# Unread bfloat16 products in TensorE's gaps of a fused cross-attention and FP4 feed-forward layer, with an earlier bias load and a new order of the work

### What is the reference?

```python
def fp4_linear(x, w):                 # FP4 values, one scale for each block of 16 along the last dim
    return einsum('bsk,nk->bsn', fp4_quant_dequant(x), fp4_quant_dequant(w))

def xattn(memory, query, seq_mask, b):            # 8 heads, depth 64
    logits = einsum('bhqd,bhkd->bhqk', Q, K) + b[0]
    logits = logits + -1e+30 * (1.0 - mask)
    return einsum('bhqk,bhkd->bhqd', softmax(logits), V)

x = x + tanh(g_xattn[0]) * xattn(ctx_2048, layernorm(x), mask, b)
n = layernorm(x)
x = x + tanh(g_ffn[0]) * fp4_linear(silu(fp4_linear(n, w_gate)) * fp4_linear(n, w_up), w_down)
```

### What was edited?

The list of stages gets new durations for five TensorE stages and new steering constants, from which another `ORDER` follows. A new function, `kept_warm`, walks through that order up to the first down product with the same estimates and gives each TensorE stage a number of additional matmuls: 0.7 of the idle time estimated ahead of it, at 110 ns each, 24 at most. TensorE issues them ahead of the stage's wait: 128x128 by 128x256 in bfloat16, operands the bits of the identity, into the bank that later takes the down sums; nothing reads the products. Another 16 stand ahead of the wait for the keys and 20 ahead of the wait for the transposed keys. Of the small loads on ScalarE's queue, the bias (now to 33 partitions) and the mask come first, and the stage that makes the bias waits for these two alone; the two gates have a semaphore of their own.

```diff
-PACES, LATENCY, PATIENCE = (1900, 2100, 4500, 200, 7500), 280, 100
-URGENT = {'W': -10700, 'G': -4300, 'D': 14000, 'B': -4500, 'S': -2300, 'Z': -3000, 'X': 4500, 'H': 11200, 'A': -6000, 'E': 1500, 'Q': 3000}
+PACES, LATENCY, PATIENCE = (200, 2600, 4000, 18200, 10100), 280, 100
+URGENT = {'W': -80200, 'G': -29300, 'D': 77200, 'B': 39400, 'S': -27200, 'Z': 60500, 'X': 3100, 'H': 6100, 'A': -112600, 'E': 30800, 'Q': 30000, 'L': 22200, 'Y': 48400, 'P': 49800}
...
-        put("QT", t, "PE", 600, ("Q", t), ("SC", 2 * t - 1))
+        put("QT", t, "PE", 520, ("Q", t), ("SC", 2 * t - 1))
...
-            put("SC", u, "PE", 1300, ("QC", t), ("Y", u - 2), ("B", 0))
+            put("SC", u, "PE", 950, ("QC", t), ("Y", u - 2), ("B", 0))
...
-            put("PT", u, "PE", 490, ("RS", u))
+            put("PT", u, "PE", 400, ("RS", u))
...
-            put("PV", u, "PE", 1200, ("PC", u), ("V", 0))
+            put("PV", u, "PE", 880, ("PC", u), ("V", 0))
...
-        put("XT", t, "PE", 650, ("XG", t))
+        put("XT", t, "PE", 500, ("XG", t))
...
+KEEP, KEEP_NS, KEEP_MOST, KEEP_COLS = 0.7, 110, 24, 256
...
+def kept_warm(order, tiles):
+
+    stages = stages_of(tiles)
+    free, end, counts = {"SP": FIRST_ISSUES, "PE": 6000}, {}, {}
+    for s in order:
+        engine, ns, before = stages[s]
+        start = max([free.get(engine, 0)] + [end[b] + (LATENCY if stages[b][0] != engine else 60) for b in before])
+        if s[0] == "DN":
+            break
+        if engine == "PE":
+            counts[s] = min(int(KEEP * (start - free["PE"]) / KEEP_NS), KEEP_MOST)
+        free[engine] = start + ns
+        end[s] = free[engine] + ARRIVAL.get(s[0], 0)
+    return counts
...
+    KEPT = kept_warm(ORDER, T)
...
+            act.dma_start(scalars[0:REST + 1, 2:3], xattn_b[None, :].broadcast_to([REST + 1, 1])
+                          ).then_inc(consts_loaded, 16)
             act.dma_start(mask_i, mask[None, :].broadcast_to([REST + 1, KEYS])).then_inc(consts_loaded, 16)
-            for n, src in ((2, xattn_b), (0, g_xattn), (1, g_ffn)):
-                act.dma_start(scalars[:, n:n + 1], src[None, :].broadcast_to([P, 1])).then_inc(consts_loaded, 16)
+            for n, src in enumerate((g_xattn, g_ffn)):
+                act.dma_start(scalars[:, n:n + 1], src[None, :].broadcast_to([P, 1])).then_inc(gates_loaded, 16)
...
-                        act.wait_ge(consts_loaded, 64)
+                        act.wait_ge(gates_loaded, 32)
...
-                    dve.wait_ge(consts_loaded, 64)
+                    dve.wait_ge(consts_loaded, 32)
...
+            def keep_warm(count):
+
+                bits = ident[:].bitcast(BF16)
+                for _ in range(count):
+                    pe.matmul(down[:, 0, 0:KEEP_COLS], bits[:, 0:P], bits[:, 0:KEEP_COLS], start=True, stop=True)
+
             pe.wait_ge(ident_made, 2)
+            keep_warm(16)
             pe.wait_ge(k_loaded, 16)
...
             last.then_inc(turn_filled, 1)
+            keep_warm(20)
             pe.wait_ge(kT_made, 2)
 
             for stage, n in ORDER:
+                keep_warm(KEPT.get((stage, n), 0))
                 if stage == "QT":
```

More of the change, by code:

```diff
@@ L453, in flamingo_layer @@
         down = bank("down")
+        gates_loaded = sem("gates_loaded")
         consts_loaded, k_loaded, v_loaded = sem("consts_loaded"), sem("k_loaded"), sem("v_loaded")
```

### What did one profiled run look like?

The page is one execution under the profiler, slowest core; times in us unless marked ns, Lnnn a source line. Parts: engine busy times, 40 slices in busy tenths (PEclk is TensorE's granted clock), DMA queues, the critical chain, the costliest instruction groups (busy, mean ns, idle before and its releaser), DMA issues.

```text
span 295.9 us, 4033 instructions; the slowest of 8 cores (289.5 to 295.9 us)
## 1 busy us (share of the span) xinstructions
PE 265.7 (90%) x1252; PEld 221.1 (75%) x1252; DVE 200.6 (68%) x521; ACT 126.7 (43%) x222; POOL 194.7 (66%) x188
## 2 busy tenths in 40 slices
PE   1366789796998999999999999999999999999985
PEld 0246577685885888888888888888888888888964
DVE  1486889889879979889681996667534445554643
ACT  2252446465564756965254354334434213221210
POOL 6024498969749989969879799979897323231210
PEclk9999999996898799999999999999999999999999
DMA  4546515502355553400538352643500000000112
GB/s 124 169 142 226 183 29 179 168 0 71 110 130 139 166 142 86 162 3 10 183 112 240 97 136 75 180 122 101 167 1 2 1 0 0 2 0 37 73 71 106
DMA packets 16497, 29.19 MB, mean 99 GB/s; under 512 B 7439, under 2 KB 7695, under 8 KB 16476
## 3 DMA queue, kind: packets, MB, share of 16 engines
q1 hardware_dynamic: 16000, 28.93, 32.9%
q10 hardware_dynamic: 476, 0.01, 0.1%
HBM read 25.76 MB, written 3.18 MB: 98 GB/s over the span
## 4 chain that ended last, share of the span: by engine, by line
PE 73%; DVE 11%; DMA 9%; POOL 2%; issue 2%; SPq 1%; ACT 1%; ACTq 0%; POOLq 0%
PE gu L1029 13%; PE gu L1031 13%; PE gu L1030 13%; PE down L1053 7%; PE down L1055 6%; PE down L1054 6%; PE tr L973 6%; PE att L998 4%; DMA columns<-g_ffn 3%; PE att L1011 3%; DMA x<-x 2%; DMA w_spread<-spread 2%; DVE w_scales L817 2%; PE att L995 2%; DVE codes L833 1%
## 5 line engine op out<-in xcount | busy, mean ns | idle before, releaser
L1029 PE MATMUL gu<-wgu_hi,xT_hi 128*128 128x512 f32 (+1 forms) x192 | 74.4, 388 | 0.0
L1031 PE MATMUL gu<-wgu_hi,xT_lo 128*128 128x512 f32 (+1 forms) x192 | 72.2, 376 | 0.0
L1030 PE MATMUL gu<-wgu_lo,xT_hi 128*128 128x512 f32 (+1 forms) x192 | 72.0, 375 | 0.0
L653 POOL TENSOR_TENSOR h<-h,scales 128x512 f32<-128x512 f32 (+2 forms) x27 | 24.4, 903 | 38.3 <-DVE scales L826 38.3
L691 POOL TENSOR_TENSOR w_in<-codes,w_spread 128x1024 f32<-128x1024 f16 (+1 forms) x18 | 40.1, 2230 | 5.9 <-DVE codes L833 5.8
L686 POOL TENSOR_TENSOR w_in<-w_in,w_spread 128x1024 f32<-128x1024 f32 (+1 forms) x18 | 34.4, 1912 | 14.3 <-DMA w_spread<-spread 14.2
L796 ACT ACTIVATE h<-gu 128x256 f32<-128x256 f32 (+1 forms) x48 | 17.3, 365 | 57.8 <-PE gu L1031 53.2
L1031 PEld LDWEIGHTS gu<-wgu_hi,xT_lo 128*128 128x128 f32 x192 | 36.5, 190 | 6.8
L1029 PEld LDWEIGHTS gu<-wgu_hi,xT_hi 128*128 128x128 f32 x192 | 36.8, 191 | 5.9
L1030 PEld LDWEIGHTS gu<-wgu_lo,xT_hi 128*128 128x128 f32 x192 | 36.7, 191 | 6.0
L935 DVE TENSOR_TENSOR h<-gu,h 128x256 f32<-128x256 f32 (+1 forms) x48 | 18.6, 392 | 30.5 <-ACT h L796 30.4
(11 more groups left out here) (87 smaller groups left out, 471.1 us busy)
## 6 DMA issues: line engine op xcount, KB each, us to landing
w_rows<-w_by_rows SPq DMA_DIRECT2D x15, 512.0 KB, 4.4
w_in<-w_by_chunks SPq DMA_DIRECT2D x15, 512.0 KB, 4.7
w_spread<-spread SPq DMA_DIRECT2D x6, 512.0 KB, 5.4
w_spread<-spread SPq DMA_DIRECT2D x10, 256.0 KB, 4.1
x<-x SPq DMA_DIRECT2D x8, 256.0 KB, 6.1
out<-x SPq DMA_DIRECT2D x8, 256.0 KB, 2.0
spread<-w_scales SPq DMA_DIRECT2D x30, 32.0 KB
w_rows<-w_by_rows SPq DMA_DIRECT2D x3, 256.0 KB, 3.1
```

The source lines that it names most:

```text
L653: pool.tensor_tensor(blocks(buf), blocks(src[:, 0:n]), of_blocks(of[:, 0:n // BLOCK]), ALU.mult).then_inc(done, 1)
L1029: pe.matmul(dst, xT_hi[:, t, k, :], hi, start=(k == 0), stop=False)
L1030: pe.matmul(dst, xT_hi[:, t, k, :], lo, start=False, stop=False)
L1031: last = pe.matmul(dst, xT_lo[:, t, k, :], hi, start=False, stop=(k == KD - 1))
```

### What were the times without the change?

| what | value |
|---|---|
| median of 3 runs | 297.1 us (296.75 to 297.4) |
| the profiled execution's own time | 297.71 us |
| span of its slowest core | 295.9 us (all cores 289.5 to 295.9) |
| busy share of TensorE, VectorE, GpSimd, ScalarE | 90%, 68%, 66%, 43% |
| TensorE's share of the chain that ended last | 73% |
| gate and up products in that chain (lines 1029 to 1031) | 13% each |

### What did the forecast say?

The end is set by how early TensorE enters the gate and up products, after a loop with VectorE, whose idle time limits the gain. Loop 6, bias load 2, slow stretch 2 to 3: about 11 us, so 286 us, range 274 to 294.

### Faster or slower?

Change in run time: -3.1%.

The changed kernel takes 288.2 us (median of 4 runs, 285.8 to 288.7) against 297.2 us before: a ratio of 0.9687, 95% interval 0.9655 to 0.972, so 9.0 us less. The profiled span is 286.5 us against 295.9.

What follows compares the result with a forecast made beforehand.

Steps and rivals of the forecast that it cites:

- The clock in the loop: Attention loop, 15 to 75 us: at the higher clock TensorE's 47.5 us of busy time shrinks to about 27.
- The loop's 6 us: Attention loop, 15 to 75 us: of VectorE's 9.4 us of idle time, an estimated 6 us can be squeezed out.
- The bias load's 2 us: Chain's first 11.4 us: moving the load of the bias's inputs ahead saves up to 3 us, of which 2 counted.
- The slow stretch after 93 us: After TensorE's idle 1.00 us at 93.4 us, transposes were slow again; the change gives another 2 to 3 us there.
- a way to be slower: Unread products overrun gaps and, with the new order, starve weight preparation; gaps after 80 us, about 300 us; slower: chance 0.08.

### Why was the prediction right, and which terms of it were off?

The prediction was 286 us from a gain of about 11 us in three terms: 6 from a shorter attention loop, 2 from the earlier bias load, 2 to 3 from a slow stretch after 93 us. Measured were 288.2 us and 9.0. The direction was right, and so was the part of the clock. That the sum came so near is partly luck: one term was too large, another too small.

**The main cause.** The unread products hold TensorE at the higher of its two clock levels (2.4 instead of 1.2 GHz) through most of the attention loop, the new order turns the time into earlier weights (the fourth weight piece is ready at 69.4 instead of 77.3 us on the median core), and the bias load adds its own part. Each of the first two alone is worth little: with the earlier bias load in all four, the old order took 294.1 us without and 292.6 with products, the new one 298.5 without and 288.2 with. So the products are worth 10.3 us in the new order and 1.5 in the old (which is within the uncertainty of those two runs), and the new order costs 4.4 us without them and saves 4.4 with them. The medians of the eight cores' spans say the same in other sizes: 10.7 and 3.0 us for the products, 3.0 lost and 4.8 saved by the order. In the chain of work that ended last, between 28 and 68 us, TensorE has 38 to 56% on each of the eight cores before and, without the unread products, 2 to 4% after. GpSimd, which prepares the weights, has nearly nothing before and 32 to 65% after.

**The clock in the loop: right.** The prediction read the lower clock from durations, not from the recorded clock: four logit products took 1.40 us where the record said 1.00 of full speed. After the change they take 0.79 us from 35 us on, and TensorE's busy time between 15 and 75 us without the unread products is 29.6 us, where the prediction had about 27. The Trainium skill, page "TensorE: Matmul & The Clock Gate", section "Seeing it yourself", warns that the recorded clock events are not to be fully trusted on this chip; the trace agrees, by 1.40 us for four products at a recorded 1.00. With the bias load alone moved, the same four products took 1.39 to 1.40 us where the record said 0.50 to 0.66.

**The loop's 6 us: the step that was too large.** It took VectorE's 9.4 idle us between 15 and 75 us as the room, and let TensorE's shorter products squeeze 6 of them out. From VectorE's first block scales to the first gate product the slowest core took 63.7 us instead of 66.3, about 2.5 less, and the median of the eight cores 61.4 instead of 65.7, 4.3 less. VectorE's idle time in this stretch fell by 1.5 us on the slowest core (10.3 to 8.8) and by 2.9 on the median (9.3 to 6.4). The prediction had one bound, VectorE's idle time, where GpSimd's work on the weights, with the round trip of their scales through memory, was a second one. In the changed kernel the fourth weight piece left GpSimd at 72.4 us, and the first gate product started at 73.24, behind TensorE's own earlier work; on every core it started 0.2 to 0.9 us after that piece was ready. In the old order with products GpSimd waited 12.3 us for spread scales, against 8.7 in the changed kernel.

**The bias load's 2 us: too small.** The prediction held up to 3 us possible and expected part of it to be lost to the other first loads. More came through: moved alone, the load brought the first block scales from 12.97 to 8.41 us, 4.6 earlier, and made the kernel 3.6 us faster. With the small loads put back as before, the changed kernel took 3.4 us more. In VectorE's order the block scales of the first weight piece stood behind the bias, and the store of these scales and a load of x behind them, so between the kernel before and the changed one the delay of 3.5 us passed down unbroken: the scales started at 12.97 us before and 9.50 after, that load at 17.49 and 14.03. What the scales wait for now is the load of the first weight rows, 7.75 us from 1.67 us on.

**The slow stretch after 93 us: right for the slowest core.** From the first gate product to the end that core's span has 213.3 us instead of 216.7, a gain of 3.4 against the 2 to 3 forecast. The clock granted from 90 to 105 us was 0.77 before and 1.00 after. Only this one of the eight cores shows less than 1.00 there before, and the median gain is 1.1 us. The even 213.2 to 213.3 us on every core stood only in kernels that had products and new order together: the part took 213.6 to 217.4 us in the old order with the bias load alone, 213.3 to 216.6 in that order with products, and 214.3 to 215.9 in the new order without them.

**The new order: not weighed.** The prediction named it as a way to be slower, together with products that overrun their gaps and stand ahead of real ones. Both happened, but not in the changed kernel. Without the products the new order is a loss of 4.4 us: VectorE stood 10.6 us waiting for slow value and logit products, where in the old order without products it stood 7.7, and in the changed kernel 1.3. In the old order with products, 31 of them lay on the chain that ended last between 66 and 75 us, right ahead of the first gate product, for 4.3 us. What this cost there is not separated from the wait for the scales. In the changed kernel six products ahead of the first gate product (0.7 us at 71 us) and ten ahead of a later gate stage (1.1 us at 104 us) lie on that chain.

Why the mask and bias now land early, their place ahead of the others or the fewer partitions that the bias is spread to, was not separated.

### What carries over to other kernels?

An engine kept at its higher clock is worth only what the next bound lets through: an order that was fitted to slow products can hide most of the gain, and one fitted to fast products can lose without them, so the two are to be tried together and apart. Where the slowest core sets the time, look at all cores before a difference is put down to one stage: here two slowest cores gave the loop 2.5 us and the medians 4.3. Look for the small load that gates the first instruction of an in-order engine: everything behind that instruction, other queues too, moves with it. And read the clock from the durations of equal instructions.

### What did the runs show of the hardware?

- TensorE fell to the lower clock after short idle times: before the change, the transposes at 93.35 us were slow (1.13 us for four, against 0.75 for the same four in the changed kernel at 66.39 us) after waits of 0.44 us and 1.00 us with work between them. A longer single wait did not always do it: in the changed kernel four transposes took 0.66 us at 15.55 us, right after a wait of 1.47 us.
- At the start the unread products had raised the clock: the first logits, at 10.16 us behind 46 of them, ran at 0.79 us for four. The Trainium skill, "TensorE: Matmul & The Clock Gate", Part 1, says that the clock follows how busy the engine has been recently and is low by default; the trace agrees, by this 0.79 us and by the 1.39 us that the first logits took without them.
- A load of one number to each of 128 partitions, issued at 2.26 us, took 9.10 us to land while bulk loads ran (144 GB/s over the first 15 us).
